# First stage without most of x; GpSimd forms the first chunk's normalised lines in two wide operations

## The edit

`degrees` loads two tiles of x instead of sixteen and keeps only their statistics; the column sums are made by products with a matrix of ones, 512 columns wide, and the degrees come in four groups, each with its own power on GpSimd. After the second and third groups GpSimd makes lines 0 and 1. The first three pieces and tiles 2 and 3 of x are loaded behind the strips, into buffers that both stages share. In the first chunk of `laplacian` VectorE takes the statistics of tile s + 2 in piece s, GpSimd makes scale and shift and forms line s in two 1024-wide operations, and ScalarE rounds it in one.

```diff
+class Head:
+    R, XR, AHEAD = 3, 4, 2
...
+    def statistics(self, dve, s):
+
+        dve.wait_ge(self.xs_in[s % self.XR], 16 * (s // self.XR + 1))
+        self.ln[s % 2].vector(dve, s // 2, self.x(s), s >= 2)
+
+    def scale(self, pool, s):
+
+        self.ln[s % 2].pool(pool, s // 2, self.lined[s % 2], s >= 2,
+                            self.keep["dinv"][:, s:s + 1].to_broadcast([P, B]))
+
+    def features(self, pool, s):
+
+        ln, y = self.ln[s % 2], self.line(s)
+        pool.wait_ge(ln.scaled, s // 2 + 1)
+        pool.tensor_tensor(y, self.x(s), over(ln.scale[:, :], D), ALU.mult).then_inc(self.stretched, 1)
+        pool.wait_ge(self.stretched, s + 1)
+        pool.tensor_tensor(y, y, over(ln.shift[:, :], D), ALU.add).then_inc(self.lined[s % 2], 1)
...
 def degrees(...)
+    X_BEHIND, MEASURE_BEHIND = {4: 0, 6: 1}, {8: 0, 10: 1}
...
         def _(sp):
+            for t in range(T):
+                sp.dma_start(up[:, cut(t)], up_d[:, cut(t)]).then_inc(a_in[t], 16)
+                sp.dma_start(lo[:, cut(t)], lo_d[:, cut(t)]).then_inc(a_in[t], 16)
...
+                if t in X_BEHIND:
+                    head.load_x(sp, X_BEHIND[t])
+            for k in range(Head.R):
+                head.load_piece(sp, k)
+            for k in range(Head.AHEAD, Head.XR):
+                head.load_x(sp, k)
...
         def _(pool):
...
             for g in range(GROUPS):
-                pool.wait_ge(measured, g + 1)
-                pool.tensor_tensor(scale[:, g * GW:(g + 1) * GW], var[:, g * GW:(g + 1) * GW],
-                                   half[:, g * GW:(g + 1) * GW], ALU.pow).then_inc(powered, 1)
-            pool.wait_ge(own, 3)
-            pool.tensor_tensor(keep["dinv"][:, :], small[:, 1], keep["halves"][:, :], ALU.pow).then_inc(powered, 1)
+                at = slice(g * GT, (g + 1) * GT)
+                pool.wait_ge(degreed, g + 1)
+                pool.tensor_tensor(keep["dinv"][:, at], small[:, 1, at], keep["halves"][:, at], ALU.pow)\
+                    .then_inc(powered, 1)
+                if g in (1, 2):
+                    pool.wait_ge(powered, g)
+                    head.scale(pool, g - 1)
+                    head.features(pool, g - 1)
...
         def _(dve):
+            for t in range(T):
+                strip(t)
...
+                if t in MEASURE_BEHIND:
+                    head.statistics(dve, MEASURE_BEHIND[t])
+                if t % GT == 1 and t > GT:
+                    degree(t // GT - 1)
+            dve.wait_ge(dia_own, T)
+            dve.tensor_reduce(keep["dia"][:, :], diag[:, :, :], AX.X, ALU.add)
+            dve.wait_ge(crossed, 1)
+            degree(GROUPS - 1)
...
         def _(pe):
...
-                for u in range(t + 1, T):
-                    at = UPPER[t] + (u - t) * P
-                    last = pe.matmul(pc[:, u:u + 1], lo[:, at:at + P], ones[:, 0:1], start=(t == 0 and u == 1),
-                                     stop=(t == u - 1), skip_group_check=True)
+                for k in range((t + 1) // CH, CH):
+                    at = max((t + 1) * P, k * CW)
+                    src = UPPER[t] + at - t * P
+                    last = pe.matmul(pc[:, k, at - k * CW:CW], wide_ones[:, :], lo[:, src:src + (k + 1) * CW - at],
+                                     start=(t == 0), stop=(t == k * CH + CH - 2), skip_group_check=True)
+                last.then_inc(columned, 1)
...
 def laplacian(...)
...
         def _(sp):
             for gp in range(PIECES):
-                piece(gp)
-                if gp < T:
-                    features(gp)
+                s = gp + Head.XR - 2
+                if gp >= 2 and s < T:
+                    sp.wait_ge(head.lined[s % 2], (s - Head.XR) // 2 + 1)
+                    head.load_x(sp, s)
+                if gp >= R:
+                    piece(gp)
...
         def _(act):
             def features(s):
-                act.wait_ge(x_in[s % 2], 16 * (s // 2 + 1))
-                for b in range(B):
-                    last = act.activation(g_hi[:, s, b * D:(b + 1) * D], xt[:, s % 2, b * D:(b + 1) * D], ACT.Relu,
-                                          bias=keep["gshift"][:, s, b:b + 1], scale=keep["gscale"][:, s, b:b + 1])
-                last.then_inc(g_high, 1)
+                act.wait_ge(head.lined[s % 2], s // 2 + 1)
+                act.activation(g_hi[:, s], y[:, s % CH], ACT.Relu).then_inc(g_high, 1)
...
         def _(pool):
+            for s in range(Head.AHEAD, T):
+                head.scale(pool, s)
+                if s >= CH:
+                    pool.wait_ge(g_low, s - CH + 1)
+                head.features(pool, s)
             prog.clear(pool)
...
         def _(dve):
             def features(s):
-                dve.wait_ge(x_in[s % 2], 16 * (s // 2 + 1))
-                if s >= 4:
-                    dve.wait_ge(g_low, s - 3)
-                for b in range(B):
-                    last = dve.tensor_scalar(y[:, s % CH, b * D:(b + 1) * D], xt[:, s % 2, b * D:(b + 1) * D],
-                                             keep["gscale"][:, s, b:b + 1], keep["gshift"][:, s, b:b + 1],
-                                             ALU.mult, ALU.add)
-                last.then_inc(g_line, 1)
-                dve.wait_ge(g_line, s + 1)
                 dve.wait_ge(g_high, s + 1)
                 dve.scalar_tensor_tensor(g_lo[:, s], y[:, s % CH], 0.0, g_hi[:, s].bitcast(F32), ALU.max,
                                          ALU.subtract).then_inc(g_low, 1)
...
             for gp in range(PIECES):
-                if gp < T:
-                    features(gp)
                 if gp:
                     add(gp + 1)
                 low(gp)
+                if gp < T:
+                    features(gp)
                 if gp == 0:
                     add(1)
+                if gp + Head.AHEAD < T:
+                    head.statistics(dve, gp + Head.AHEAD)
```

More of the change, by code:

```diff
@@ L99, in early, with held @@
         return [self.nc.alloc_semaphore(f"{name}{k}") for k in range(n)]
+    def held(self):
+        sems, self.live = self.live, []
+        return sems
     def adopt(self, sems):
@@ L200, with __init__, x, line @@
 UPPER = [sum(T - k for k in range(t)) * P for t in range(T + 1)]
-def degrees(prog, io, keep, up_d, lo_d, x_tiles, a_col, wc_t):
+class Head:
+    R, XR, AHEAD = 3, 4, 2
+    def __init__(self, prog, io, keep, ctx, x_tiles):
+        self.io, self.keep, self.x_tiles = io, keep, x_tiles
+        self.raw = prog.sb(ctx, "l0_raw", [P, self.R, 2, CW])
+        self.ut = prog.sb(ctx, "l0_ut", [P, B, CW])
+        self.y = prog.sb(ctx, "l0_y", [P, CH, W])
+        self.raw_in, self.xs_in = prog.sems("l0_raw_in", self.R), prog.sems("l0_xs_in", self.XR)
+        self.ln = [LayerNorm(prog, ctx, f"l0_ln_first{k}", B) for k in range(2)]
+        self.lined, self.stretched = prog.sems("l0_lined"), prog.sem("l0_stretched")
+    def x(self, s):
+        k = s % self.XR * 2
+        return self.ut[:, k:k + 2].rearrange("p a (b f) -> p (a b) f", f=D)
+    def line(self, s):
+        return self.y[:, s % CH].rearrange("p (b f) -> p b f", f=D)
+    def load_piece(self, sp, gp):
+        for k, name in enumerate(("rows", "pieces")):
+            sp.dma_start(self.raw[:, gp % self.R, k], self.io[name][gp // T, gp % T])\
+              .then_inc(self.raw_in[gp % self.R], 16)
+    def load_x(self, sp, s):
+        sp.dma_start(self.x(s), self.x_tiles[s]).then_inc(self.xs_in[s % self.XR], 16)
+    def statistics(self, dve, s):
[10 more added lines that the diff above has]
+        pool.tensor_tensor(y, y, over(ln.shift[:, :], D), ALU.add).then_inc(self.lined[s % 2], 1)
+def degrees(prog, io, keep, up_d, lo_d, head, a_col, wc_t):
     nc = prog.nc
[L206 to L210, removed]
+    GROUPS = 4
+    GT = T // GROUPS
+    X_BEHIND, MEASURE_BEHIND = {4: 0, 6: 1}, {8: 0, 10: 1}
     with ExitStack() as ctx:
@@ L213, in degrees @@
         lo = prog.sb(ctx, "d_lo", [P, UPPER[T]])
[L214 to L220, removed]
         diag = prog.sb(ctx, "d_diag", [P, T, P])
+        cross = prog.sb(ctx, "d_cross", [P, GT, P])
         sym = prog.sb(ctx, "d_sym", [P, T])
+        csum = prog.sb(ctx, "d_csum", [P, T])
         small = prog.sb(ctx, "d_small", [P, 3, T])
@@ L226, in degrees @@
         wide_a = prog.sb(ctx, "d_wide_a", [P, 2, P])
-        pc = prog.ps(ctx, "d_pc", [P, 512])
+        wide_ones = prog.sb(ctx, "d_wide_ones", [P, P])
+        pc = prog.ps(ctx, "d_pc", [P, CH, 512])
         pw = prog.ps(ctx, "d_pw", [P, 512])
         sem = lambda s: prog.sem(f"d_{s}")
-        wa_in, a_in, x_in = sem("wa_in"), prog.sems("d_a_in", T), prog.sems("d_x_in", XR)
+        wa_in, a_in = sem("wa_in"), prog.sems("d_a_in", T)
         set_up, wa_wide, wa_summed = sem("set_up"), sem("wa_wide"), sem("wa_summed")
         added, relued, columned = sem("added"), sem("relued"), sem("columned")
[L233 to L237, removed]
+        degreed, powered, own = sem("degreed"), sem("powered"), sem("own")
```

(130 more changed lines are left out.)

## What the kernel has to compute

```python
h = jnp.maximum(_layernorm(x, axis=-1), 0.0)          # x: 8 x 2048 x 128
# first layer, A = adj (2048 x 2048):
HW = jnp.einsum('bnf,fo->bno', H, W)
A_norm = jax.nn.relu((A + A.T) * 0.5)
D = jnp.sum(A_norm, axis=1)
D_safe = jnp.where(D > 0, D, 1.0)
d_inv_sqrt = jnp.where(D > 0, D_safe ** (-0.5), 0.0)
DAD = d_inv_sqrt[:, None] * A_norm * d_inv_sqrt[None, :]
L_norm = jnp.eye(N, dtype=H.dtype) - DAD
out = jnp.einsum('nm,bmo->bno', L_norm, HW)
x = x + relu(out)
# three more layers follow (attention, a graph convolution with recurrences, a batch-normed one)
```

## Where the time went without the edit

| what | value |
|---|---|
| time, median of 3 runs | 2812.82 us (2805.61 to 2818.81) |
| the profiled execution's own time | 2810.04 us |
| its span in the profile | 2808.2 us |
| TensorE (PE) busy | 2612.4 us, 93% |
| VectorE (DVE) busy | 2070.2 us, 74% |
| ScalarE (ACT) busy | 1535.2 us, 55% |
| GpSimd (POOL) busy | 459.3 us, 16% |
| first load of the second stage issued | 81.46 us |

### Its profile

How to read it: one execution, slowest core, us unless ns; L and a number is a source line. 1 busy time by engine, 2 the same in 40 slices (tenths; PEclk the granted TensorE clock), 3 DMA queues, 4 the chain that set the end, 5 groups by cost and what they waited for, 6 DMA issues and landing times. The chain is left out here.

```text
span 2808.2 us, 38649 instructions
## 1 busy us (share of the span) xinstructions
PE 2612.4 (93%) x13989; PEld 2210.5 (79%) x13989; DVE 2070.2 (74%) x3537; ACT 1535.2 (55%) x2473; POOL 459.3 (16%) x260
## 2 busy tenths in 40 slices
PE   7689999799999998999999998998989898999988
PEld 7578887799999996888887876777868687878744
DVE  8767666567777756776756866878797877787877
ACT  2674554646666555343444344767776675444456
POOL 2100011100011003233301421001101102213420
PEclk9999999799999999999999999999999999999999
DMA  9545444412222327986677774101112217877626
GB/s 375 169 153 183 168 156 141 161 46 76 76 76 91 91 74 244 321 277 232 227 264 264 261 257 154 48 33 51 53 44 55 80 30 224 312 265 246 216 105 255
DMA packets 306973, 460.20 MB, mean 164 GB/s; under 512 B 18496, under 2 KB 143456, under 8 KB 303584
## 3 DMA queue, kind: packets, MB, share of 16 engines
q1 hardware_dynamic: 303328, 445.23, 47.1%
q10 hardware_dynamic: 3456, 12.58, 1.1%
HBM read 369.51 MB, written 88.23 MB: 163 GB/s over the span
## 5 line engine op out<-in xcount | busy, mean ns | idle before, releaser
L1248 PE MATMUL l_acc<-l_a_hi,l_g_hi 128*128 128x512 f32 x1344 | 526.9, 392 | 15.4 <-DVE l_g_lo L1162 15.4
L1248 PE MATMUL l_acc<-l_a_lo,l_g_hi 128*128 128x512 f32 x1344 | 524.3, 390 | 0.0
L1248 PE MATMUL l_acc<-l_a_hi,l_g_lo 128*128 128x512 f32 x1344 | 524.1, 390 | 0.0
L1689 PE MATMUL n_acc<-n_hb,n_p 128*128 128x129 f32 x4096 | 472.5, 276 | 24.8 <-DVE n_p L1615 19.6
L1689 PEld LDWEIGHTS n_acc<-n_hb,n_p 128*128 128x128 f32 x4096 | 464.5, 192 | 28.9 <-issue 15.2
L1081 ACT ACTIVATE l_a_hi<-ring_a 128x1024 fp32r<-128x1024 f32 x168 | 178.1, 1060 | 475.6 <-PE l_acc L1248 453.1
L1615 DVE SCALAR_TENSOR_TENSOR n_p<-ring_a,n_cols,c_mT 128x2048 f32<-128x2048 f32 x128 | 296.9, 2346 | 92.1 <-ACT ring_a L1578 73.7
L1044 POOL TENSOR_TENSOR ring_h<-ring_h 128x512 f32<-128x512 f32 x120 | 230.7, 1927 | 762.7 <-DMA ring_h<-h 344.9
L1159 DVE TENSOR_TENSOR l_a_lo<-ring_a,l_a_hi 128x1024 fp32r<-128x1024 f32 x168 | 229.0, 1363 | 159.7 <-ACT l_a_hi L1081 159.5
L2319 ACT ACTIVATE r_gate<-r_ps,r_bias 128x512 f32<-128x512 f32 (+2 forms) x504 | 296.2, 642 | 79.8 <-PE r_ps L2491 57.0
L1248 PEld LDWEIGHTS l_acc<-l_a_hi,l_g_hi 128*128 128x128 f32 x1344 | 253.2, 188 | 70.2 <-issue 12.1
(11 more groups left out here) (266 smaller groups left out, 4334.4 us busy)
## 6 DMA issues: line engine op xcount, KB each, us to landing
ring_a<-in_adjT_dram SPq DMA_DIRECT2D x288, 512.0 KB, 4.4
ring_h<-h SPq DMA_DIRECT2D x192, 256.0 KB, 4.9
ring_h<-h2b SPq DMA_DIRECT2D x96, 256.0 KB, 4.7
l_raw<-in_rows_dram SPq DMA_DIRECT2D x64, 256.0 KB, 3.0
l_raw<-in_adjT_dram SPq DMA_DIRECT2D x64, 256.0 KB, 3.8
x_ends<-x SPq DMA_DIRECT2D x16, 1024.0 KB, 8.9
x<-x_ends SPq DMA_DIRECT2D x16, 1024.0 KB, 7.2
l_xt<-in_x_dram SPq DMA_DIRECT2D x30, 512.0 KB, 3.5
```

Of the source, the lines that this page charges most:

```text
L1248: last = pe.matmul(acc[:, i], lhs[:, g % RING, b * D:(b + 1) * D], rhs[:, g % RING, cc * CW:(cc + 1) * CW], start=(j == 0 and lhs is g_hi ...
L1689: last = pe.matmul(acc[:, k, o:o + D + 1], pr[:, j % DEPTH, t * P:(t + 1) * P], hb[:, b.par, j], start=(j == 0 and o == 0), stop=(j == T - 1),
```

## Forecast, written ahead of the run

GpSimd's forming of lines was taken to pace the first chunk: 62 + 12 + 120 + 8 = 202 us, 15 us later than before, with later chunks unchanged. Forecast 2828 us, range 2800 to 2856.

## Measured

About level: a run takes 0.30% more time than it did.

The changed kernel takes 2821.36 us (median; 2816.77 to 2826.84) against 2813.43 us for the kernel before on the same chips: the ratio is 1.0030, with a 95% interval of 1.0024 to 1.0037. It is 7.9 us slower. The profiled execution spans 2819.1 us.

What follows compares the result with a forecast made beforehand.

Steps and rivals of the forecast that it cites:

- The reason given for the sign: First chunk: GpSimd makes each line in 8.6 us against 5.9 us for TensorE's piece, so GpSimd paces the chunk.
- The term of the sum that was mis-sized: First chunk, GpSimd: one 1024-wide operation at 2.7 us, between half of 2048-wide 4.7 us and twice 512-wide 1.9 us.
- the prediction's own sum: First chunk: stage closes at 62 us, plus 12, 120 for fourteen lines, and 8, ends at 202 us.
- the 512-wide row: GpSimd profile row from before the change: 1.9 us per 512-wide operation, doubled as one bound for a 1024-wide one.
- The shift: First chunk, GpSimd: 0.5 us a line, beside power 1.8 us and gain 0.5 us.
- The first stage: Strips land near 49 us; GpSimd stretches line 1 before the fourth degree group; stage closes near 62 us instead of 81.
- Line 2: Start of the first chunk: its statistics stand behind the diagonal piece on VectorE, 12 us into the stage.
- rounding and the last piece: End of the first chunk, after the fourteen lines: 8 us.
- the chunk's last product: End of the first chunk: forecast at 202 us, 15 us later than the 187 us summed for the kernel before.
- The step that failed: First chunk: a line is GpSimd's own operations plus hops of 0.4 us, 8.6 us; fourteen lines are 120 us.
- The rival in the prediction: First chunk: wide operations at 2.4 us, cheaper power and shift, line 7.0 us, chunk end 180 us, kernel 2806 us; no separate chance.

## Afterwards

### Why the prediction was right, and what it had wrong

**Outcome and main cause.** A kernel 15 us slower was forecast, with a range of 2800 to 2856 us; it became 7.9 us slower (2821.36 against 2813.43 us), in the range. At 0.30% it lies within 0.5%, to which the prediction gave a chance of 0.28; it gave 0.50 to slower by more than that. The reason given for the sign was right as to the engine: GpSimd's forming of a line, not TensorE, sets the pace of the first chunk. The first product came 18.7 us earlier, but 14 lines at 7.6 us each cost the first chunk 24.2 us. With one of the two wide operations left out the line took 5.9 us, and the kernel 2796.4 us, 0.52% less than before the change.

**The term of the sum that was mis-sized.** The prediction took 2.7 us for a 1024-wide operation, between half of a 2048-wide and twice a 512-wide one. It took 1.9 us, less than both bounds and no longer than the 512-wide one. Fourteen lines with two such operations are 22 us less than forecast. With 1.9 us in its place the prediction's own sum gives a line of 7.0 us, a first chunk that ends at 180 us, and so 2806 us, faster and not slower. That the sign came out right is therefore in part luck: the stalls that follow, which the sum did not have, took the difference back. That the 512-wide row stands for operations stretched by VectorE is likely after what was seen here, but was not tested.

**What cancelled part of it.** The shift, the last of GpSimd's three small operations for a line, was put at 0.5 us and took 1.06 us, since it waited for VectorE; the line came to 7.62 us instead of 8.6 us, 14 lines to 106.8 us instead of 120 us. The first stage was to close at 62 us and closed at 68.4 us: the sum let GpSimd form line 1 behind the third degree group, but left out that VectorE, which prepares the last degrees, is held up by the wide operations. Three such hold-ups (1.80 us for a step of 0.17 us, 2.40 us for an addition of 0.82 us, 1.74 us for a step of 0.17 us) add 4.8 us to VectorE's work, which the trace shows without a gap up to the last degrees; what makes up the rest of the 6.4 us was not traced. Line 2 was begun 10.2 us into the second stage (12 us forecast), and rounding and the last piece took 9.3 us (8 us forecast). So the chunk's last product ended at 194.7 us, forecast 202 us. Before the change it ended at 189.7 us, and not near 187 us as the prediction had summed: the chunk ended 5.1 us later than before, not 15 us.

**The step that failed.** The line was summed from GpSimd's own operations and hops, as if VectorE only filled the gaps. The period was a ring through three engines: wide operation on GpSimd, two roundings on ScalarE, two subtractions on VectorE, and then GpSimd's shift, which could not finish before the second subtraction did. Forming VectorE's two small results before the power with reductions of 0.16 us, where one had been held up to 1.83 us, changed nothing (2821.5 us), for they are not in the ring. Letting ScalarE round the matrix piece ahead of the line, with all the arithmetic kept, shortened the period from 7.62 to 7.07 us in the mean (6.98 us in the middle of the chunk) and the kernel to 2812.7 us, level with before (ratio 1.000, 0.9991 to 1.0010). So the order of two ScalarE instructions, through the stall that it causes on GpSimd, is worth the whole loss that was measured.

**The rival in the prediction.** It said that the kernel would reach 2806 us, with the first chunk ending at 180 us, if a line took 7.0 us, by way of cheaper wide operations and small ones. The wide ones were cheaper even than that, 1.9 against 2.4 us, and the stall took it back. In the reordered kernel, with a line of 7.07 us, the first chunk ended at 187.2 us, 7.2 us later than in the rival, and 2812.7 us were measured. Most of the 7.2 us is the first stage, which closed at 68.5 us there and not at 62 us.

**What the sum did not have.** Of the 7.9 us, 1.6 us in the profiled execution are the projections behind the first chunk (the products with the weights that follow it) at the lower clock, 9.01 us instead of 7.38 us, after a wait of 3.62 us instead of 3.17 us; 0.9 us are a longer wait before those of the third chunk. In the reordered kernel the projections behind the first chunk took 7.38 us again, but those behind the third took 9.04 us, after a wait of 2.44 us. So this price isn't tied to the first chunk, and what decides where it falls stays open.

The Trainium skill, page "SBUF — State Buffer", section "Who interferes with whom", says that a VectorE instruction with two SBUF inputs, or a `tensor_scalar` in a two-port mode, and a GpSimd instruction that reads SBUF lock each other out for a whole instruction, and that `tensor_reduce` never does. The traces agree for the shift (1.06 us behind a two-input subtraction and 0.20 us without it), for `tensor_scalar` (1.83 us behind a wide operation) and for the reduction in its place (0.16 us). They don't for GpSimd's power, which reads SBUF too: during one of 1.69 us VectorE's two-input addition took its usual 0.69 us.

### What to carry to other kernels

When work moves to GpSimd beside a busy VectorE, don't sum GpSimd's operations alone: write down for one period which VectorE instructions have two inputs in SBUF or are `tensor_scalar`, and when, for each can hold up GpSimd and be held up by it. An operation that is longer than its shape needs, and ends where the other engine's does, is the mark of it. Then look for the ring: what must end before the held-up operation can, and which engine's order can let it end earlier; here it was two instructions on ScalarE.

### What the runs showed of the hardware that was not expected

- Not every GpSimd operation holds VectorE up. During the 1.69 us power (139.57 to 141.26 us in the changed kernel) VectorE's two-input 512-wide addition took its usual 0.69 us.
- A stall that was taken away came back elsewhere as long as the ring stood: with VectorE's two small operations formed by reductions GpSimd's idle 0.25 us went, but power and gain grew from 1.69 and 0.46 us to 1.82 and 0.61 us, and VectorE's mask from 0.42 to 1.34 us in the mean.
- A 1024-wide operation on GpSimd took 1.90 us with an operand spread over 128 elements, while the 512-wide ones elsewhere in the kernel averaged 1.93 us before the change: a duration of GpSimd taken from another stage is no safe measure.
